# Attention loop of a graph network: where the set numbers are loaded, and the order of a turn on two engines

## What was changed

VectorE and TensorE load the four set numbers of a turn in that turn (`Windows` with a ring of 1). On VectorE the comparison of the keys opens the tick, followed by the load, and the last small step (`select` 2) moves from the end of a tick to the head of the next, behind the load; the hardware loop has four turns instead of eight. On TensorE the sums come first in a tick, followed by the load and the expansion.

```diff
--- before.py
+++ after.py
@@ -1029,7 +1029,7 @@
         @block.vector
         def _(dve):
 
-            windows = Windows(nc, dve, mybir.EngineType.DVE, K.reg_kw, KWINDOWS - 1, U, 2 * RG, 7)
+            windows = Windows(nc, dve, mybir.EngineType.DVE, K.reg_kw, KWINDOWS - 1, U, 1, 0)
 
             def spread(j, b):
                 dve.wait_ge(s_kr[b], filled(j, b, RG, 16))
@@ -1066,8 +1066,12 @@
 
             def tick(t, h, has):
                 slot = lambda skew: (h - skew) % RG
+                if has(1):
+                    spread(t - 1, slot(1))
                 if has(7):
-                    w = windows.of(t - 7, (h - 7) % (2 * RG))
+                    w = windows.of(t - 7, 0)
+                if has(4):
+                    select(t - 4, slot(4), 2)
                 for u in range(U):
                     if has(7):
                         add(t - 7, slot(7), u, w[u])
@@ -1075,12 +1079,8 @@
                         select(t - 3, slot(3), u - 1)
                 if has(3):
                     select(t - 3, slot(3), 1)
-                if has(1):
-                    spread(t - 1, slot(1))
-                if has(3):
-                    select(t - 3, slot(3), 2)
-
-            ticks(dve, GROUPS, 2 * RG, 7, tick)
+
+            ticks(dve, GROUPS, RG, 7, tick)
             dve.wait_ge(s_acc, KSTEPS)
 
         @block.scalar
@@ -1107,7 +1107,7 @@
 
         @block.tensor
         def _(pe):
-            windows = Windows(nc, pe, mybir.EngineType.PE, K.reg_kw, KWINDOWS - 1, U, RG, 2)
+            windows = Windows(nc, pe, mybir.EngineType.PE, K.reg_kw, KWINDOWS - 1, U, 1, 0)
 
             def expand(j, b):
                 w = windows.of(j, b)
@@ -1135,7 +1135,7 @@
                     pe.matmul(sum_ps[b % 2][u // 2][:, u % 2, :], keyhot[:, b, u, :], px[:, b, u, :],
                               start=True, stop=True).then_inc(s_sum, 1)
 
-            pipeline(pe, GROUPS, RG, [(2, expand), (5, sums), (2, turn_back)])
+            pipeline(pe, GROUPS, RG, [(5, sums), (2, expand), (2, turn_back)])
 
 
 def node_update(nc, K, T, acc):
```

## The computation

```python
x = (node_inp @ W).reshape(N, H, D)
es = jnp.einsum('nhd,hd->nh', x, a_s)
ed = jnp.einsum('nhd,hd->nh', x, a_d)
logit = leaky_relu(es[src] + ed[dst], 0.2)        # masked by relation
mx = segment_max(logit, dst)
p = jnp.exp(logit - mx[dst]) * mask[:, None]
den = segment_sum(p, dst)
alpha = p / jnp.where(den > 0, den, 1.0)[dst]
out = segment_sum(alpha[..., None] * x[src], dst)
```

## Baseline

| | before |
|---|---|
| median of three runs | 5188.45 us (5185.74 to 5194.14) |
| the profiled execution | 5182.15 us, span 5180.2 us |
| mean granted TensorE clock, whole span | 0.808 |
| first and last start of an add of the attention loop (L1065) | 1364.5 us, 2058.1 us |
| VectorE busy, 1400 to 1700 us | 217.26 us of 300 |
| TensorE matmuls busy, 1400 to 1700 us | 228.85 us of 300 |
| granted clock, 1400 to 1700 us | 0.82 |

### Profiler output for the unedited kernel

The page is one execution under the profiler, slowest core; times in us unless marked ns, Lnnn a source line. Parts: engine busy times, 40 slices in busy tenths (PEclk is TensorE's granted clock), DMA queues, the critical chain, the costliest instruction groups (busy, mean ns, idle before and its releaser), DMA issues. The chain is left out here.

```text
span 5180.2 us, 102507 instructions
## 1 busy us (share of the span) xinstructions
PE 3355.6 (65%) x17643; PEld 2303.1 (44%) x17644; DVE 3694.1 (71%) x11391; ACT 1174.5 (23%) x2421; POOL 3390.4 (65%) x2907
## 2 busy tenths in 40 slices
PE   5322222221477777557887888787887787878768
PEld 2111111111366666534555555454554455545547
DVE  7686555556677777877877777777777777777764
ACT  3100000001333333532222222222222222222221
POOL 3677777777444443005888888888888878888870
PEclk9655555555688888778999999999999999999989
DMA  6566666664466666337888888888888888888875
GB/s 189 173 193 194 192 195 191 194 193 136 94 158 157 158 158 161 117 121 194 184 182 181 180 179 179 177 182 179 178 179 178 181 180 180 178 179 178 181 147 156
DMA packets 714037, 891.76 MB, mean 172 GB/s; under 512 B 112381, under 2 KB 544481, under 8 KB 713726
## 3 DMA queue, kind: packets, MB, share of 16 engines
q0 software_dynamic: 217200, 396.10, 37.6%
q1 hardware_dynamic: 439758, 392.80, 26.6%
q10 hardware_dynamic: 56976, 101.87, 6.4%
HBM read 652.30 MB, written 238.06 MB: 172 GB/s over the span
## 5 line engine op out<-in xcount | busy, mean ns | idle before, releaser
L1629 POOL DMA_INDIRECT sums<-msg_bsum,k_sidx x831 | 1322.4, 1591 | 285.3 <-issue 240.7
L1766 PEld LDWEIGHTS msg_both_ps<-msg_onehot,msg_hid 128*128 128x128 f32 x3712 | 551.5, 206 | 1216.1 <-DVE msg_bsum L1673 686.6
L1643 POOL DMA_INDIRECT msg_ga<-ab,k_bsrc x832 | 826.9, 994 | 349.7 <-issue 199.4
L1779 PE MATMUL msg_pre_ps<-msg_rw,msg_lt 128*128 128x512 f32 x1856 | 1030.1, 639 | 9.2 <-DMA msg_rw<-ab 9.2
L1731 ACT ACTIVATE msg_low_ps<-msg_xs 128x512 f32<-128x512 f32 x928 | 558.0, 601 | 1985.0 <-DVE msg_xs L1700 1970.8
L680 POOL DMA_INDIRECT max_xe<-rows,l_index x832 | 810.9, 975 | 261.2 <-issue 253.3
L1766 PE MATMUL msg_both_ps<-msg_onehot,msg_hid 128*128 128x64 f32 x3712 | 615.9, 292 | 514.0 <-DVE msg_bsum L1673 500.0
L1710 DVE TENSOR_TENSOR msg_hid<-msg_xs,msg_low_ps 128x512 f32<-128x512 f32 x928 | 635.8, 685 | 89.8 <-ACT msg_low_ps L1731 72.3
L1768 PE MATMUL msg_both_ps<-msg_hid,msg_same 128*128 128x256 f32 x1856 | 653.8, 436 | 0.0
L1699 DVE TENSOR_TENSOR msg_xs<-msg_pre_ps,msg_ga 128x256 f32<-128x256 f32 x928 | 390.2, 420 | 361.6 <-issue 149.8
L1023 POOL TENSOR_TENSOR att_px<-l_outside,att_p 128x544 f32<-128x544 f32 x257 | 285.4, 1111 | 435.2 <-PE att_sum_ps L1135 303.1
(11 more groups left out here) (297 smaller groups left out, 4804.5 us busy)
## 6 DMA issues: line engine op xcount, KB each, us to landing
msg_rw<-ab SPq DMA_DIRECT2D x928, 128.0 KB
l_outside<-xe SPq DMA_DIRECT2D x1028, 72.0 KB, 2.4
xe<-max_xe SPq DMA_DIRECT2D x104, 576.0 KB, 3.0
max_src<-srcs ACTq DMA_DIRECT2D x104, 512.0 KB, 3.9
att_keyrow<-key ACTq DMA_DIRECT2D x257, 128.0 KB, 3.3
msg_lt<-in_efT SPq DMA_DIRECT2D x928, 32.0 KB
rows<-node_rows SPq DMA_DIRECT2D x50, 288.0 KB
max_begin<-begin ACTq DMA_DIRECT2D x104, 128.0 KB
```

Of the source, the lines that this page charges most:

```text
L1629: pool.indirect_dma_start(T.sums[k % 2], bass.IndirectOffsetOnAxis(ap=K.sidx[:, k:k + 1], axis=0), bsum[:, (k + 1) % SB, :], None, compute ...
L1643: pool.indirect_dma_start(ga[:, (k + 1) % RB, :], None, T.ab, bass.IndirectOffsetOnAxis(ap=K.bsrc[:, k:k + 1], axis=0)).then_inc(s_ga[k % ...
L1766: pe.matmul(fwd_ps[u % 2][:, q * WIN:(q + 1) * WIN], hid[:, b % 2, u, HID + q * P:HID + (q + 1) * P], onehot[:, b, u, :], start=True, stop ...
L1779: pe.matmul(pre_ps[u % 2][:, :], lt[:, b, u, :], rw[:, b % 2, u, :], start=True, stop=True).then_inc(s_pre, 1)
```

## A guess before measuring

The attention's one-turn loop between VectorE and TensorE was to set the pace: 2.48 us plus 0.1 for DMA waits, 2.58 us; 257 turns take 663 us instead of 694, 31 us less, so 5157 us, range 5118 to 5198.

## Measured

The kernel now needs 3.2% more time.

| | before | after |
|---|---|---|
| median of four runs | 5187.09 us | 5356.83 us (5354.16 to 5357.12) |
| ratio | | 1.0324, 95% interval 1.0306 to 1.0342 |
| span of the profiled execution | 5180.2 us | 5354.9 us |
| attention: first to last start of an add (L1065) | 1364.5 to 2058.1: 693.6 us | 1365.5 to 2139.2: 773.7 us |
| one of 257 turns | 2.70 us | 3.01 us |

The kernel is 170 us slower. The span grew by 175 us, in two places: 80 us in the attention, and 103 us in the message stage of the second layer, whose code the change doesn't touch (the stretches between and behind the two took some 8 us less).

A forecast was written before the change was run, and what follows sets the result against it.

The forecast's parts named there:

- The gain that the forecast started from: Attention, VectorE: spreading the thirty loads of 32 set numbers takes away 0.31 us per turn, leaving 2.39 of 2.70.
- The comparison covers the load: Attention, VectorE: a four-number load of about 0.33 us is covered by the key comparison of 0.35 us.
- The sums in front close a loop of one turn: Attention, VectorE and TensorE: reduction, fourth add, second sums, expansion, next reduction close in one turn, say 2.48 us.
- The rival: Attention: at the lower clock four sums take 2.16 us, the loop about 3.2, kernel about 5215 us; slower: chance 0.15.

## Afterwards

### Why the prediction was wrong

The change loads four set numbers in every turn on both engines, behind VectorE's comparison of keys, and puts TensorE's four sums ahead of its expansion. The forecast was 5157 us, 31 us less than before; the kernel took 5357 us, ratio 1.0324. The main causes are two. The larger is one that the forecast didn't look for: **VectorE's code for the message loop came to lie elsewhere, and VectorE now waits 3.9 us each time that loop turns back, 55 times; the stage takes 103 us longer by it.** The other is the one-turn loop between VectorE and TensorE, found but priced too low; it costs 66 of the 80 us that the attention grew by. The gain that the forecast started from, loads covered by the comparison, didn't come either: 14 us were lost there. Even without the message stage's share the kernel is slower, by 1.7%.

**The message stage: not in the sum at all.** The forecast counted the changed loop and held the other stages fixed. But the changed VectorE code is 187 instructions shorter, and all of VectorE's code behind it moved. The stage went from 2650 to 2752 us. With nothing added to the changed kernel but 59 instructions without work ahead of that stage, it took 2643 us and the kernel 5262 us, 1.0169 of before; with 69 such instructions in the kernel before, the stage took 2751 us and the kernel 1.0204 of before. The instruction queue carries the sign: 30 packets between 3000 and 5000 us where the stage is fast, 235 to 238 where it is slow. That is (235 - 30) packets in 2000 us, about 42 passes of 48 us, or nearly five packets of 8.2 KB per pass. We read this as the loop's instructions being fetched anew each time round; the packets don't name their engine, but between these runs of each kernel only VectorE's code was moved. With TensorE's part of the change alone the stage kept its 2645 us and the queue its 29 packets. At the head of its passes VectorE stood 212 us in all, yet the stage grew by 103 us alone: at the same time an older wait, the issue before `msg_bsum` (L1673), fell from 159.5 to 9.3 us.

The Trainium skill, "Runtime: NRT & Kernel Launch", section "Instruction fetch mechanics", says that most engines (TensorE is the exception that it names) hold 512 instructions, two blocks of 256, and that a taken branch to a target outside this window "forces a DMA fetch of the target page before execution can continue". The traces agree in kind: the wait stands right behind the loop's branch, once for each of its 55 turnings back, and the instruction queue is busy in the same runs. The block of 256 instructions isn't settled by these runs: the two slow places lie 256 apart and the two fast ones 128, which fits blocks of 128 as well.

**"The comparison covers the load": failed.** The load of four numbers was put at 0.33 us, an eighth of the 2.6 us stop for 32, and under the comparison's 0.35 us. If it was covered, the last small step had to start 0.26 us behind the comparison as before (1612.53 to 1612.79 in the rows below). After the change it is 0.57 us (1713.36 to 1713.93), 0.31 us longer: the price was right, but none of it was hidden. In the kernel before:

```profile
1612.53 0.35 DVE L1038 TENSOR_SCALAR att_keyT<-att_keyrow,k_part 128x512 bf16<-128x512 bf16 x1
1612.79 0.18 DVE L1058 TENSOR_TENSOR att_arg<-att_leaky,att_dv 128x32 f32<-128x32 f32 x1
```

and after, at the first turn of a pass of the hardware loop:

```profile
1707.59 0.35 DVE L1038 TENSOR_SCALAR att_keyT<-att_keyrow,k_part 128x512 bf16<-128x512 bf16 x1 [0.29 <-issue]
1708.27 0.19 DVE L1058 TENSOR_TENSOR att_arg<-att_leaky,att_dv 128x32 f32<-128x32 f32 x1 [0.33 <-issue]
```

The hardware loop of four turns instead of eight turns back twice as often, and each time 0.29 us of issue stand before the comparison. In total, from 1400 us to the end of the attention, VectorE waits 79 us for issue before these two operations where it waited 80 us before the adds: the stops were spread, not hidden. With the loads in every turn but TensorE's old order, the attention took 708 us against 694: no gain from the loads, a loss of 14 us. About as much, 13 us, is issue at the turning back of VectorE's shorter hardware loop; the two weren't measured apart.

**"The sums in front close a loop of one turn": right, but mis-sized.** The second pair of sums waits for the fourth add, the expansion stands behind these sums and its load, and the next reduction waits for the expansion. The forecast made it 2.48 us (its terms add up to 2.43 to 2.57, not 2.45 to 2.55). The terms, with what one of the shortest turns showed: reduction to end of the fourth add 1.49, measured 1.50; signal to the sums 0.05, measured 0.05; pair of sums to the expansion 0.53, measured 0.70, as the load isn't hidden behind the pair and leaves 0.17 us of issue; expansion to the reduction 0.36 to 0.5, measured 0.61. In the last term the 0.26 us was read from an expansion with no idle before it; right behind a load, at the full clock, the four expansions take 0.56 us, and in the kernel before, too, they took 0.59 us behind a load (1607.59 us). Together 2.86 us, above the 2.70 us that a turn took before, which by itself makes the change a loss. The mean turn took 3.01 us: the pair of sums to the expansion is 0.79 to 0.82 us in the turns beside it (1707.25 to 1708.04, 1710.41 to 1711.23), and a turn at the turning back of VectorE's hardware loop took 3.10 us by VectorE's own two stops, without a wait for TensorE. Putting the expansion in front of the sums again brought the attention from 774 to 708 us, and the wait of the reduction for the expansion was gone; TensorE's part alone on the kernel before made it 815 us, with 120 us of that wait.

**The rival named the wrong lever.** The forecast's slower case rested on a lower clock stretching the loop. The granted clock from 1400 to 1700 us was 0.82 before and 0.83 after, and the turn of 2.86 us had its pairs of sums at the short 0.73 us, against 2.16 us for four at the lower clock. Of the turns that began between 1400 and 2045 us, the 112 with a mean granted clock of at least 0.95 took 3.01 us on average and the 43 with at most 0.55 took 3.06 us, not the 3.2 us of the forecast's slower case. At the lower clock the longer pair of sums is partly made up for: the load leaves no idle before the expansion's weights (1605.10 us), and the expansion takes 0.37 us (1605.32 us) instead of 0.56. The loop costs more than the old turn at the full clock too, so no drop of the clock is needed for the loss. That this slower case names the way in which the time moved is luck: its 5215 us is 142 us short, and its cause wasn't the one at work.

### What to carry to other kernels

When a wait orders two engines, follow it round until it comes back to its start and count in how many turns it does; moving work behind an operation that waits for the other engine can turn a loop of two turns into one of one turn. Price such a loop with rows taken right behind a load or a wait, not with rows that had no idle before them. And after any change of code size, compare every later loop, and the instruction queue's packets, before the difference is put down to the change itself: here 59 instructions without work took the kernel from 1.0324 to 1.0169 of before, about as much as the whole rest of the change cost.

### What the runs showed of the hardware

A stage whose hardware loop has 315 VectorE instructions ran 4% slower (2643 to 2650 us in three runs against 2751 to 2752 us in three others) by the place of VectorE's code in the program alone, with 3.9 us of idle at each of its 55 turnings back and about five extra packets of 8.2 KB per pass on the instruction queue.

A load of four set numbers right behind a comparison of 0.35 us put the next small step off by 0.31 us, so nothing of it was hidden. At a granted clock of 1.00 four expansions right behind TensorE's load took 0.56 to 0.59 us, against 0.26 us for a row of the kernel before with no idle before it; at 0.50 they took 0.37 us, with no idle after the load.
